# Two loads ahead of two stores on the DMA queue, and a gated product ahead of a sum on VectorE

## What was changed

On SyncE the last two stores of half 0 (groups 22 and 23) are issued behind loads 0 and 1 of half 1: store 22 ahead of load 2, store 23 ahead of load 3. On VectorE, at group 46, the gated product of group 47 comes ahead of the sum of sequence 7.

```diff
             LAG = 7
             for r in range(NH):
                 if r:
-                    for it in range(SG - LAG, SG):
+                    for it in range(SG - LAG, SG - 2):
                         store(r - 1, it, it % 4)
                 sp.wait_ge(sent[r], 16 * HT * TOP0)
                 for it in range(8):
+                    if r and it in (2, 3):
+                        store(r - 1, SG - 4 + it, it)
                     load(r, it, it % 4)
                     if it >= LAG:
                         store(r, it - LAG, (it - LAG) % 4)
@@ VectorE, groups of the routed experts
                 if step == 1:
                     sum_experts(2 * q)
-                if step == 2:
+                if step == 2 and n < N - 2:
                     sum_experts(2 * q + 1)
                 if step == 3:
                     mix(q, False)
@@
                 if n + 1 < N:
                     hidden(n + 1, (n + 1) % 2)
+                if step == 2 and n == N - 2:
+                    sum_experts(2 * q + 1)
```

## The computation

```python
x = L0_attn_x
xn = _layernorm(x)
s = _L0_attn_ref(xn, ...)          # complex recurrence along the sequence
g = _silu(_L0_ffn_ref(xn, ...))    # mixture of 32 experts, top 4, and a shared expert
x = x + s * g
xn = _layernorm(x)
s = _L1_attn_ref(xn, ...)          # softmax attention within each sequence
g = _silu(_L1_ffn_ref(xn, ...))    # mixture of 8 experts, top 2, computed densely
x = x + s * g

# the routed part of _L0_ffn_ref, for the experts chosen per token
g = jnp.einsum('th,ehi->tei', x, w_gate)
u = jnp.einsum('th,ehi->tei', x, w_up)
act = jax.nn.silu(g) * u           # the gated product
eo = jnp.einsum('tei,eih->teh', act, w_down)
routed = jnp.einsum('te,teh->th', combine, eo)   # the weighted sum
```

## The kernel as it stood

| | before |
|---|---|
| median of 3 runs | 457.99 us (457.82 to 462.27) |
| profiled execution, span | 457.9 us |
| PE busy | 380.8 us (83%) |
| DVE busy | 319.3 us (70%) |
| ACT busy | 258.1 us (56%) |
| POOL busy | 275.2 us (60%) |
| L1397 gated product, VectorE | x48, mean 553 ns |
| L1014 eviction of a down product, ScalarE | x48, mean 585 ns |
| L1023 copy of a turned product, ScalarE | x48, mean 584 ns |
| L736 one down matmul, TensorE | x384, mean 284 ns |

### Its profile

How to read it: one execution, slowest core, us unless ns; L and a number is a source line. 1 busy time by engine, 2 the same in 40 slices (tenths; PEclk the granted TensorE clock), 3 DMA queues, 4 the chain that set the end, 5 groups by cost and what they waited for, 6 DMA issues and landing times. The chain is left out here.

```text
span 457.9 us, 8825 instructions
## 1 busy us (share of the span) xinstructions
PE 380.8 (83%) x2582; PEld 350.1 (76%) x2582; DVE 319.3 (70%) x1153; ACT 258.1 (56%) x505; POOL 275.2 (60%) x324
## 2 busy tenths in 40 slices
PE   0695986995089999995999999788998998889994
PEld 0583875884089999994999999767986977779983
DVE  6869689769137667662757677672699999995643
ACT  2233114421036767662566766537898886788882
POOL 5935777777777777763777777517777777100000
PEclk9999899799579999995999999959999999899998
DMA  7899993111256667636577675312222222000000
GB/s 187 273 365 314 296 408 135 54 52 46 88 177 208 214 220 223 197 127 201 160 216 227 199 210 159 123 47 56 66 63 60 73 61 64 24 14 25 11 24 23
DMA packets 45901, 65.16 MB, mean 142 GB/s; under 512 B 8585, under 2 KB 23330, under 8 KB 45858
## 3 DMA queue, kind: packets, MB, share of 16 engines
q1 hardware_dynamic: 37666, 47.83, 32.7%
q0 software_dynamic: 8192, 16.79, 12.7%
HBM read 28.93 MB, written 35.65 MB: 141 GB/s over the span
## 5 line engine op out<-in xcount | busy, mean ns | idle before, releaser
L548 POOL DMA_INDIRECT slot_rows<-xn_tok,slot_of x128 | 127.8, 999 | 49.7 <-issue 38.7
L562 POOL DMA_INDIRECT onehot<-expert_rows,slot_of x64 | 63.7, 996 | 40.6 <-DMA expert_rows<-zeros 21.8
L562 POOL DMA_INDIRECT route_tmp<-expert_rows,slot_of x64 | 62.7, 979 | 19.5 <-issue 19.5
L1397 DVE TENSOR_TENSOR act<-sg,ps 128x384 f32<-128x384 f32 x48 | 26.6, 553 | 56.1 <-ACT sg L1005 55.2
L736 PE MATMUL ps<-w_dn,actT 96*128 x384 | 53.6, 284 | 2.2 <-ACT zeros L1014 2.2
L736 PEld LDWEIGHTS ps<-w_dn,actT 96*128 96x128 f32 x384 | 48.7, 199 | 2.9 <-issue 2.9
L720 PE MATMUL ps<-ident,rows 128*128 128x128 f32 x192 | 30.8, 286 | 18.3 <-DMA rows<-slot_rows 16.7
L1005 ACT ACTIVATE sg<-ps 128x384 f32<-128x384 f32 x48 | 23.5, 490 | 37.8 <-PE ps L745 37.0
L720 PEld LDWEIGHTS ps<-ident,rows 128*128 128x128 f32 x192 | 24.9, 147 | 20.5 <-issue 15.3
L745 PE MATMUL ps<-w_gu,raw_fc 128*128 x192 | 38.0, 344 | 1.0 <-DVE act L1397 0.5
L1014 ACT COPY zeros<-ps 128x512 f32<-128x512 f32 x48 | 28.1, 585 | 18.8 <-PE ps L736 18.7
(11 more groups left out here) (240 smaller groups left out, 897.6 us busy)
## 6 DMA issues: line engine op xcount, KB each, us to landing
slot_rows<-zeros SPq DMA_DIRECT2D x12, 1024.0 KB, 11.8
rows<-slot_rows SPq DMA_DIRECT2D x48, 256.0 KB
expert_rows<-zeros SPq DMA_DIRECT2D x48, 256.0 KB, 2.1
x_tok<-in_L_attn_x_dram SPq DMA_DIRECT2D x8, 256.0 KB, 4.9
slot_rows<-xn_tok,slot_of POOLq DMA_INDIRECT x128
out_dram<-raw_fc SPq DMA_DIRECT2D x16, 128.0 KB, 1.8
w_dn<-in_L_ffn_w_down_dram SPq DMA_DIRECT2D x1, 1536.0 KB, 15.6
onehot<-expert_rows,slot_of POOLq DMA_INDIRECT x64
```

What stands on the lines that cost most here:

```text
L548: g.indirect_dma_start(out=slot_rows[r], out_offset=bass.IndirectOffsetOnAxis(ap=slot_of[:, n:n + 1], axis=0), in_=xn_tok[:, r * HT + t, : ...
L562: g.indirect_dma_start(out=gath[b % 4][:, j, :], out_offset=None, in_=expert_rows[r], in_offset=bass.IndirectOffsetOnAxis(ap=slot_of[:, n: ...
L1397: v.tensor_tensor(act[u][:].rearrange("p (a b) i -> p a b i", a=2), sg[u][:].rearrange("p (a b) i -> p a b i", a=2), ps[:, 1 + 2 * u:3 + 2 ...
```

## Measured

About level: a run takes 0.48% less time than it did.

| | before | after |
|---|---|---|
| median of 20 runs | 459.88 us (457.82 to 462.82) | 457.58 us (453.93 to 459.71) |
| ratio to before | 1 | 0.9952, 95% interval 0.9932 to 0.9972 |
| span of the profiled execution | 457.9 us | 456.0 us |

The kernel became faster by 0.5%, about 2.2 us (0.0048 x 459.9), with an interval of 1.3 to 3.1 us. The profiled execution of the kernel after took 457.90 us for its span of 456.0 us; the other executions, too, take about 1.9 us more than their spans. So the span of 457.9 us before stands for a time of about 459.8 us, and is close to the median of 20 runs and not to the 457.99 us of the first three.

What follows compares the result with a forecast made beforehand. The prediction took GpSimd's back-to-back gathers to bound half 1: earlier loads worth about zero, attention's first matmul 2.6 us earlier through VectorE's order, 2.1 us counted to the end, from 457.99 to 455.9 us, range 453.7 to 458.2.

Steps and rivals of the forecast that it cites:

- this work fits into VectorE's wait for the last gathered rows: End of half 1: last turn and second-last down product fit into the wait before the sum of sequence 7; 2.1 us gained.
- The work left behind the last gathered rows: Behind the last sum: SiLU 0.6 us, copy 0.58, eviction 0.59, last down product about 2.0, eviction 0.59.
- the 2.6 us that TensorE was to gain: First matmul of attention at 302.0 us instead of 304.63; VectorE's normalisation and gates may leave 2.1 us to the end.
- the earlier restart of half 1 is absorbed: TensorE starts half 1 about 3.4 us earlier, but gathers and store do not; only VectorE's first wait, 3.86 us, lengthens.
- The first part alone: End of half 0: issuing the last two stores behind loads 0 and 1 of half 1 was claimed worth about zero.
- The way to the slower side: Half 1: lower TensorE clock, last gated product not ready by 295 us, sum queues behind it; about 460 us.
- the longer wait near 276: VectorE's wait for gathered rows at 276.33 us, 3.86 us before, was to grow because TensorE starts half 1 earlier.

## Review

### Why the prediction was right, and where it was off

- The main cause of the gain is the order on VectorE. With the gated product of the last group computed ahead of the sum of sequence 7, and nothing else changed, the kernel took 0.9941 (0.9913 to 0.9968) of its time before, about 2.7 us less; the full change gave 0.9952 (0.9932 to 0.9972), about 2.2 us less. The prediction had 2.1 us less, from the idea that this work fits into VectorE's wait for the last gathered rows. The profile shows it there: product at 292.23 us, its turn on TensorE at 293.74, the second-last down product at 294.76, the sum at 295.21. Up to sequence 0's first exponential, counted from the start of the last sum, the profiles show 12.3 us instead of 14.3, with the reordering alone and with the full change. In these profiles half 0 also ended 1.5 to 2.3 us sooner than in the kernel before, which the change does not explain. So how much of the 2.7 us is the mechanism's is not settled to better than a microsecond. A kernel that takes the same idea further gained 5.4 us with a late end of half 0.
- The forecast of 455.9 us was laid from 457.99 us, the median of three runs. The median of 20 is 459.88. The measured 457.58 us lies inside the range of 453.7 to 458.2 although the starting point was 1.9 us too low; it is the difference that was forecast well.
- The work left behind the last gathered rows was named rightly: SiLU, copy, eviction, one down product at the clock's lower level (granted 0.50; 2.07 us, estimated 2.0), eviction. The prediction put the first matmul of attention at 302.0 us, and it started at 302.01. That close a match is luck: the last sum started 0.30 us sooner than assumed, and from there it took 6.80 us and not 6.5. VectorE's normalisation and gates were forecast to hold back part of the 2.6 us that TensorE was to gain. Counted from the start of the last sum, TensorE gained 2.32 us and VectorE's first minimum 1.98 us.
- That the earlier restart of half 1 is absorbed was right. TensorE restarted 0.35 us behind the start of the last eviction of half 0 instead of 3.99 us, and VectorE's wait at the gathered rows of sequence 5 grew from 3.86 to 6.58 us. The plainest evidence is the kernel before with the last two stores between the second and third load: TensorE restarted 0.25 us ahead of the last eviction's start, the gathers began as long after it as before (3.50 us), and the time was 0.9999 (0.9973 to 1.0026). With a quarter of half 0's gathers left out, these waits were gone and the kernel took 452.1 us instead of 460.2.
- The step that was off: "The first part alone is worth about zero". With only the loads moved ahead of the stores the kernel took 1.0036 (1.0006 to 1.0065) of its time, a loss of about 1.7 us, small beside the 1.0023 (0.9996 to 1.0050) that the unchanged kernel gave against itself. The prediction took the start of the gathers as fixed, since the last store waits for the same eviction as before. It does, and it issued right behind it, but three loads of 256 KB were ahead of it on the queue, the third issued 1.6 us earlier (full change) and 0.9 us earlier (moved loads alone). From the eviction's start to the first gather it was 4.05 us (full change) and 4.93 us (moved loads alone) instead of 3.48. With both stores ahead of the third load it was 3.50 us again and no loss was measured. The Trainium skill, page "DMA: Bandwidth & Descriptors", section "Queues, rings and completion order", says that one engine's DMAs use one row of rings on the same 16 DMA engines, and that each consumes its descriptors in ring order. By that rule a store starts behind the loads' remaining descriptors; these lags agree.
- The way to the slower side that the prediction named was seen in part. Behind the longer wait near 276 us the granted clock fell. The windows view of the kernel after (stretch, its length, busy time of PE, PEld, DVE, ACT and POOL with their instructions, granted clock, DMA share, GB/s):

```profile
277.00:280.00 3.00, 2.46 (x14) 2.47 (x15) 2.70 (x8) 2.06 (x5) 2.34 (x3) 0.68 0.16 44
280.00:283.00 3.00, 3.00 (x19) 2.98 (x18) 2.62 (x17) 1.41 (x4) 2.14 (x3) 0.75 0.44 131
```

  Before, both stretches were at 1.00. The down product of eight instructions took 1.84 us there instead of about 1.06. But the gated product began at 292.23 us and was done at 292.78, 2.4 us ahead of the sum, so it cost nothing.
- What stays open: holding GpSimd up ahead of the gathers by 2.9 us cost nothing that could be measured, in two series (0.9996 and 1.0009), and about 10 us cost only 7.5 us (1.0164, 1.0136 to 1.0191). The gathers do reach the end, but not microsecond for microsecond. So it is shown that a recent load ahead of the last store makes the gathers start late, but not that the 1.7 us lost with the loads alone come from that only.

### What to carry to other kernels

- Where an in-order engine waits for data that comes late, look behind the wait for work that does not need that data, on this engine and on those that it feeds. Here a kernel with one such product moved took about 2.7 us less, and moving the first gates and ScalarE's copies ahead as well brought it to about 5.4 us (0.9882, 0.9856 to 0.9907), no worse than any other kernel here that computes the whole result.
- Ask who needs the end of a store before you put a load ahead of it. An issue right on time does not mean an unchanged landing, and here the gathers of the whole next half waited for that store.

### What the runs showed of the hardware

- The time from the start of an eviction over its 256 KB store to the first instruction that waits for the store's landing was the same within 0.01 us in seven profiles with the queue's order kept (3.47 or 3.48 us). Counted from the store's issue it was 2.87 us, and 3.43, 4.32 and 4.87 us with a load of 256 KB issued 1.64, 0.93 and 0.49 us earlier on the same queue.
- TensorE's granted clock was at its lower level over an idle stretch and stayed there when work resumed. In the profile before it was 0.50 of full speed (1.2 of 2.4 GHz) from 209 to 218 us: TensorE stood still from 209 to 213 and was busy throughout from 215 to 218. In the profile after, whose wait there was 0.38 us, it was 1.00 over the same stretch. This did not show in the time either: with the reordering on VectorE alone, where the first turns of half 1 still took 1.11 us instead of 0.66, the kernel was no slower than with the full change.
- How soon half 0 ends moved by up to 2.4 us between kernels whose work is the same up to there (last eviction at 206.93 to 209.36 us). With differences of 2 us to be explained, single profiles had to be compared from a common event on, not by their ends.
